# A second attention's masking order, and the order of work on its first input

## The edit

In the second attention, VectorE now masks both tiles of a pair, then inverts the first tile's sums, copies out both turned tiles of the batch before, and inverts the second's. The negated maximum is made with a `tensor_reduce` of one element per result in place of a `tensor_scalar` by -1. The addition of the output bias `xo_b` to `X` moves from ahead of the attention to the end of its first round. TensorE transposes the first half of the attention's input inside the second half of the perturbed expert's last matmul group, ScalarE copies it ahead of the second half's norm, and VectorE takes the first half's queries between the second half's statistics and its normalisation. In `keys_low`, eight chained instructions on the biases' keys become two, over a copy of the low halves (`blow`) that is made in the first step of the search.

```diff
--- before.py
+++ after.py
@@ -338,6 +338,7 @@
     nnext = sb("nnext", [P, 1])
     warm = sb("warm", [P, 1])
     bkey = sb("bkey", [P, 4, 8], U16)
+    blow = sb("blow", [P, 4, 8], U16)
     below = sb("below", [P, 4, 8])
     nbias = sb("nbias", [P, 1])
     signs = sb("signs", [P, 1])
@@ -593,7 +594,7 @@
         def ffn_in(name, w1, h):
             fm(name, w1, 2 * name[-1], FT, half[h])
 
-        def ffn_out(one, two, e, h, n_f, hid, w2, between=()):
+        def ffn_out(one, two, e, h, n_f, hid, w2, between=(), meanwhile=search):
             for f in range(n_f):
                 written(pe, (one, e, h, f))
             ps = claim(pe, (two, e, h)).rearrange("p (c n) -> p c n", c=2)
@@ -605,7 +606,7 @@
                     if j == 1 and k == 2 * n_f - 1:
                         ins.then_inc(filled((two, e, h)), 1)
                     if (j, k) in between:
-                        search()
+                        meanwhile()
 
         def attended(h):
             loaded("mo_w")
@@ -887,17 +888,20 @@
                     pe.wait_ge(S("w1_perturbed"), f + 1)
                 ffn_in(("c1", 1, h, f), c_w1[1], h)
         pe.wait_ge(S("w2_perturbed"), 4)
-        for h in range(NH):
-            ffn_out("c1", "c2", 1, h, 4, c_hid[1], c_w2[1])
-
-        loaded("xq_w", "xk_w", "xv_w")
-        for h in range(NH):
+
+        def d_turned_input(h):
             pe.wait_ge(S("d_z"), h + 1)
             to_fm("dT", h, Z)
-            written(pe, ("dT", h))
-            fm(("dq", h), d_wq, 0, FT, half[h])
-            if h == 0:
-                keys("d", d_wk, 0)
+
+        ffn_out("c1", "c2", 1, 0, 4, c_hid[1], c_w2[1])
+        ffn_out("c1", "c2", 1, 1, 4, c_hid[1], c_w2[1], [(1, 4)], lambda: d_turned_input(0))
+        loaded("xq_w", "xk_w", "xv_w")
+        written(pe, ("dT", 0))
+        fm(("dq", 0), d_wq, 0, FT, half[0])
+        keys("d", d_wk, 0)
+        d_turned_input(1)
+        written(pe, ("dT", 1))
+        fm(("dq", 1), d_wq, 0, FT, half[1])
         second_attention()
         loaded("xo_w")
         for h in range(NH):
@@ -1302,8 +1306,8 @@
         act.preload_act_table_set(TABLE)
 
         norm(0)
+        copy_fm(("dT", 0), FT[:, :, half[0]])
         norm(1)
-        copy_fm(("dT", 0), FT[:, :, half[0]])
         keys("d", "xk_b", 0)
         copy_fm(("dT", 1), FT[:, :, half[1]])
         second_attention()
@@ -1539,9 +1543,9 @@
                 link(dve.tensor_scalar(KEY[:, q, :], KEY[:, q, :], cand[:, q:q + 1], 65535.0, ALU.not_equal, ALU.mult))
                 link(dve.tensor_tensor(KEY[:, q, :], KEY[:, q, :], low_half[:, q, :], ALU.max))
                 link(dve.tensor_tensor(KEY[:, q + 2, :], low_half[:, q, :], other[:, q, :], ALU.max))
-            for q in range(4, 8):
-                link(dve.tensor_scalar(key(q, 1), key(q, 0), cand[:, q:q + 1], 65535.0, ALU.not_equal, ALU.mult))
-                link(dve.tensor_tensor(key(q, 1), key(q, 1), srcs[q].bitcast(U16)[:, 0::2], ALU.max))
+            link(dve.tensor_tensor(below[:], bkey[:], each(cand[:, 4:8], 8), ALU.not_equal))
+            link(dve.scalar_tensor_tensor(out=bkey[:], in0=below[:], scalar=65535.0, in1=blow[:], op0=ALU.mult,
+                                          op1=ALU.max))
             start_phase(NSTEP1)
             thr_bits = thr[:].bitcast(I32)[:, 0, :]
             dve.tensor_scalar(thr_bits, thr_bits, 16, None, ALU.logical_shift_left)
@@ -1565,6 +1569,12 @@
                 accept(s - 1)
             dve.wait_ge(S("smask_ready"), 3 * s + 1)
             dve.tensor_reduce(cnt[:, 4:8], below[:], AX.X, ALU.add)
+            if s == 0:
+                link(dve.memset(blow[:], 0))
+                for q in range(4):
+                    n = srcs[q + 4].shape[1]
+                    ins = dve.tensor_copy(blow[:, q, 0:n], srcs[q + 4].bitcast(U16)[:, 0::2])
+                link(ins)
 
         def search():
 
@@ -1692,8 +1702,9 @@
                         rany[:, b:b + 1], -3.0e38, ALU.add, ALU.max, rmx[:, b % 2, j:j + 1])
                 ins.then_inc(taken(("dS", b, s)), 1)
                 written(dve, ("dS", b, s))
-                dve.tensor_scalar(nmx[:, b % 2, 2 * s:2 * s + 2], rmx[:, b % 2, 2 * s:2 * s + 2], -1.0,
-                                  None, ALU.mult).then_inc(S("d_max"), 1)
+                dve.tensor_reduce(nmx[:, b % 2, 2 * s:2 * s + 2],
+                                  rmx[:, b % 2, 2 * s:2 * s + 2].rearrange("p (a o) -> p a o", o=1),
+                                  AX.X, ALU.max, negate=True).then_inc(S("d_max"), 1)
 
             def invert(b, s):
                 if b >= 2:
@@ -1710,17 +1721,20 @@
                 dve.tensor_copy(d_turned[b % 2][:, s, :], ps).then_inc(taken(("dPT", b, s)), 1)
 
             for i in range(NB + 2):
-                for s in range(4):
+                for s in (0, 2):
                     if i < NB:
                         masked(i, s)
-                        if s % 2:
-                            invert(i, s - 1)
+                        masked(i, s + 1)
+                        invert(i, s)
                     if 0 < i <= NB:
                         transposed(i - 1, s)
-                    if i < NB and s % 2:
-                        invert(i, s)
-                    if s == 1 and i > 1:
+                        transposed(i - 1, s + 1)
+                    if i < NB:
+                        invert(i, s + 1)
+                    if s == 0 and i > 1:
                         attended("d", i - 2, 14, "xv_b")
+                if i == 0:
+                    link(dve.tensor_tensor(X[:], X[:], over(row("xo_b"), 4), ALU.add))
                 if i in (1, 2):
                     high_part(i - 1)
 
@@ -1913,8 +1927,6 @@
                                                in1=X[:, t, :], op0=ALU.mult, op1=ALU.add)
             ins.then_inc(taken(("c2", e, h)), 1)
             written(dve, ("c2", e, h))
-            if e:
-                norm_half(h, "d_z")
 
         search()
         add_expert(0, w_clean, 0)
@@ -1936,10 +1948,12 @@
         link(dve.tensor_reduce(rany[:], d_mask, AX.X, ALU.max))
         link(dve.tensor_scalar(rany[:], rany[:], 0.0, None, ALU.is_ge))
         add_expert(1, w_others, 0)
+        norm_half(0, "d_z")
         add_expert(1, w_others, 1)
-        for h in range(NH):
-            queries("dq", h, "xq_b", 0.25)
-        link(dve.tensor_tensor(X[:], X[:], over(row("xo_b"), 4), ALU.add))
+        statistics(1, X)
+        queries("dq", 0, "xq_b", 0.25)
+        normalise(1, X, Z, norms[0], "d_z")
+        queries("dq", 1, "xq_b", 0.25)
         second_attention()
         for h in range(NH):
             ps = finished(dve, ("dmo", h)).rearrange("p (c n) -> p c n", c=2)
```

## The program it belongs to

```python
# perturbed experts (L0_ffn)
a = abs(w); s = sort(a.ravel()); k = int(n * 0.05)
tier = where(a >= s[n - k], -1, where(a <= s[k - 1], 1, 0))
perturbed = w + 0.8 * w * tier
out = sum_e probs_e * (gelu(x @ W1_e + b1_e) @ W2_e + b2_e)
# second context attention (L1_xattn): 16 heads of 16, 64 queries, 256 keys
q, k, v = z @ Wq + bq, ctx @ Wk + bk, ctx @ Wv + bv
scores = (q @ k.T) / sqrt(16)
attn = softmax(where(mask == 0, -1e9, scores))
x = x + (attn @ v) @ Wo + bo
```

## Baseline

| what | before |
|---|---|
| median of 3 runs (lowest to highest) | 601.94 us (601.48 to 602.63) |
| the profiled execution: its time, its span | 601.87 us, 600.1 us |
| TensorE, VectorE, ScalarE, GpSimd busy | 533.2, 429.9, 288.3, 113.8 us |
| share of the chain that ended last: TensorE, VectorE, ScalarE | 63%, 24%, 7% |

### Its profile

How to read it: one execution, slowest core, us unless ns; L and a number is a source line. 1 busy time by engine, 2 the same in 40 slices (tenths; PEclk the granted TensorE clock), 3 DMA queues, 4 the chain that set the end, 5 groups by cost and what they waited for, 6 DMA issues and landing times.

```text
span 600.1 us, 12479 instructions
## 1 busy us (share of the span) xinstructions
PE 533.2 (89%) x4922; PEld 452.6 (75%) x4922; DVE 429.9 (72%) x1184; ACT 288.3 (48%) x587; POOL 113.8 (19%) x130
## 2 busy tenths in 40 slices
PE   5789999789899986999898898887899968999997
PEld 4678888678775865788686676665789968989987
DVE  3787788768885567565795588887698885786463
ACT  3246666532425864573340566664225312975550
POOL 0225543320010000000000476876000000000000
PEclk9969999779898987888998999998899989999999
DMA  8940000000020000300003600000020002223001
GB/s 286 414 171 3 1 2 3 3 0 1 2 71 1 2 2 0 91 2 2 2 1 151 269 2 1 2 1 2 1 72 2 2 2 71 71 75 135 1 2 37
DMA packets 8394, 29.35 MB, mean 49 GB/s; under 512 B 1808, under 2 KB 3472, under 8 KB 6032
## 3 DMA queue, kind: packets, MB, share of 16 engines
q1 hardware_dynamic: 8336, 28.55, 13.1%
HBM read 28.02 MB, written 0.52 MB: 48 GB/s over the span
## 4 chain that ended last, share of the span: by engine, by line
PE 63%; DVE 24%; ACT 7%; issue 5%; POOL 0%; DMA 0%; SPq 0%; DVEq 0%; ACTq 0%
PE psum L561 22%; PE psum L542 13%; PE psum L603 7%; DVE PR L1690 4%; DVE RC L1562 4%; PE psum L573 4%; PE psum L552 3%; PE psum L589 2%; PE psum L650 2%; ACT PR L1124 2%; PE psum L636 2%; PE psum L772 1%; ACT RC L1104 1%; DVE FT L1630 1%; PE psum L533 1%
## 5 line engine op out<-in xcount | busy, mean ns | idle before, releaser
L1104 ACT ACTIVATE RC<-BIG,nbias 128x2048 bf16<-128x2048 uint16 x31 | 62.0, 2000 | 31.6 <-DVE nbias L1510 28.0
L1562 DVE TENSOR_SCALAR RC<-BIG,cand 128x2048 bf16<-128x2048 uint16 x93 | 67.1, 777 | 0.0
L573 PEld LDWEIGHTS psum<-onesb,RC 128*128 128x128 bf16 x1488 | 43.4, 97 | 17.0 <-issue 9.8
L573 PE MATMUL psum<-onesb,RC 128*128 128x1 bf16 x1488 | 45.3, 164 | 8.5 <-DVE RC L1562 6.9
L2151 POOL TENSOR_SCALAR PR<-PR,rinv 128x256 f32<-128x256 f32 x48 | 45.5, 962 | 25.7 <-DVE rinv L1703 25.7
L1124 ACT ACTIVATE PR<-PR,nmx 128x256 f32<-128x256 f32 x64 | 32.0, 500 | 31.7 <-DVE nmx L1695 31.6
L2123 POOL TENSOR_SCALAR PR<-PR,rinv 128x256 f32<-128x256 f32 x32 | 32.6, 1030 | 50.4 <-DVE rinv L1652 50.4
L542 PE MATMUL psum<-FT,RA 128*128 128x256 f32 x112 | 32.2, 447 | 5.7 <-ACT FT L1093 5.7
L542 PE MATMUL psum<-CTX,RA 128*128 128x256 f32 x128 | 33.8, 410 | 2.0 <-DVE PT L1710 1.0
L542 PE MATMUL psum<-FT,RC 128*128 128x256 f32 x128 | 31.6, 401 | 3.6 <-DVE RC L1603 2.2
L1086 ACT ACTIVATE lnv<-mv,eps 128x2 f32<-128x2 f32 x20 | 5.9, 294 | 57.4 <-DVE mv L1415 57.4
(11 more groups left out here) (276 smaller groups left out, 1315.3 us busy)
## 6 DMA issues: line engine op xcount, KB each, us to landing
RA<-in_fw SPq DMA_DIRECT2D x8, 1024.0 KB, 4.7
RC<-in_ffn_w SPq DMA_DIRECT2D x2, 1024.0 KB, 11.3
RA<-in_lin_w SPq DMA_DIRECT2D x2, 1024.0 KB, 18.1
CTX<-in_ctx SPq DMA_DIRECT2D x1, 1792.0 KB, 15.9
rows<-in_rows SPq DMA_DIRECT2D x1, 1674.0 KB, 6.9
RB<-in_mask SPq DMA_DIRECT2D x2, 512.0 KB, 6.4
RC<-in_eq_w SPq DMA_DIRECT2D x1, 1024.0 KB, 4.7
RC<-in_ek_w SPq DMA_DIRECT2D x1, 1024.0 KB, 6.9
```

Of the source, the lines that this page charges most:

```text
L573: ins = pe.matmul(ps[:, q:q + 1], smask[:, q, i * P:(i + 1) * P], onesb[:], start=(i == 0), stop=(i == 15))
L1104: act.activation(smask[:, 0, :], KEY[:, 0, :], ACT.Sign, bias=nbias[:], accum_out=signs[:])\
L1562: dve.tensor_scalar(smask[:, q, :], key(q, phase), cand[:, q:q + 1], None, ALU.is_lt)\
```

## Timing with the edit

The edit saved 1.0% of the run time.

| | before | after |
|---|---|---|
| median (lowest to highest) | 601.87 us (601.48 to 602.63), 4 runs | 588.98 us (586.22 to 591.37), 4 runs |
| the profiled execution: its time, its span | 601.87 us, 600.1 us | 589.21 us, 587.4 us |
| ratio of after to before, 95% interval | | 0.9895 (0.9846 to 0.9944) |

What follows compares the result with a forecast made beforehand. VectorE was taken to pace the second attention, with TensorE close behind limiting the gain. Attention 4.6, input 4.4 and key rebuild 0.7 us sum to 9.7 us, so 592.2 us, between 588.0 and 597.0.

Steps and rivals of the forecast that it cites:

- The exclusion of VectorE and GpSimd: Second attention: scalar negations wait for GpSimd tensor-tensor operations, 11.2 us for 32 against 5.4 us running freely; a reduction should not wait.
- The tile order: Second attention: with both tiles masked first, the second's exponentials run under the two copies, removing most of VectorE's 9.6 us idle.
- the way to a slower kernel that the prediction named: Second attention: turned copies behind two masks hold TensorE up to 0.9 us in each of 16 pairs, about 607 us; slower 0.06.
- The ceiling by TensorE's idle time: Second attention: VectorE could save about 12 us, but TensorE can gain little more than its 4.6 us idle before the scores.
- The input: Ahead of the attention: 2.65 us wait, 1.22 us bias addition and a little of the slow projection go, 4.4 us in all.
- a little: First projection ahead of the attention, 3.24 us: only a little of its slowness counted within the 4.4 us.
- The key rebuild: Rebuilding of bias keys: eight chained instructions, about 1.9 us, become two; half of the 1.4 us saved counted, 0.7 us.

## Review

### Why the prediction was right in its time and wrong in two of its steps

The forecast was 592.2 us, from 588.0 to 597.0 us; measured were 588.98 us. **The main cause of the gain is two independent pieces of the change: the row maximum's negation no longer waits for GpSimd (5.6 to 5.9 us in two pairs of kernels that differ in nothing else), and the attention's first half starts without a gap on TensorE (6.0 us at the first mask, about 5 us net).** The rest of the change brought nothing that can be seen. That the forecast gain of 9.7 us lies so near the 10 us that the traces give to the change is partly luck: the input gave 1.6 us more at the first mask than forecast, the key rebuild 0.7 us less, and the attention's part came out at its forecast only because the new input and the new tile order took back 1.4 us of what the reduction gave.

**The exclusion of VectorE and GpSimd: right.** The claim was that the scalar negation waits while a GpSimd tensor-tensor operation runs, and that a reduction would not. With nothing changed but that line, the stretch from the first to the last mask went from 75.32 to 69.46 us. The same line makes 70.33 or 75.91 us with the new input and the old tile order, all four at a granted clock of 1.00. With the line put back in the changed kernel it went from 70.86 to 75.98 us, there at a clock of 0.96. The reduction's own speed is not the reason: it takes 0.155 us beside 0.169 us for a negation that nothing holds up, under 0.5 us in all 32. With the scalar form kept and only GpSimd's eight subtractions moved out of the way it was 71.34 us, and the 32 negations took 6.0 us instead of 10.7 us. In the trace of the kernel before, seven negations overlap a subtraction, and each ends 0.02 to 0.03 us after it, as here:

```profile
386.99 1.28 POOL L2170 TENSOR_TENSOR RC_r<-RC,RB_r 128x512 fp32r<-128x512 f32 x1
...
387.58 0.72 DVE L1695 TENSOR_SCALAR nmx<-rmx 128x2 f32<-128x2 f32 x1
```

In the Trainium skill, the page "SBUF — State Buffer", section "Who interferes with whom", says that VectorE's `tensor_scalar` can enter a mode that takes the port pair shared with GpSimd for the whole instruction, and that `tensor_reduce` on trn2 never contends; for GpSimd's subtractions these traces agree, with 0.72 us for the scalar form beside a subtraction and 0.15 us for the reduction inside one.

**The tile order: wrong.** The prediction counted on masking both tiles first to remove most of VectorE's 9.6 us of idle time ahead of the reciprocals. The idle time did fall, to 4.7 us, but it was not on the path. With the old order put back beside the reduction, the idle time was 9.2 us again and the stretch from the first to the last mask took 70.33 us, 0.5 us less than with the new order. Under the new order VectorE waits 5.0 us ahead of its masks instead of 0.4 us. The two copies of turned tiles now come behind two masks, and TensorE's idle time ahead of the scores, 1.9 us with the old order and the reduction, is 5.1 us with the new order. That is the way to a slower kernel that the prediction named, at up to 0.9 us in each of 16 pairs of tiles; it exists, at about 0.5 us in that stretch for all pairs together. The stretch does not show all of it: with the old order TensorE makes 120 of the turning matmuls before the last mask, and after the change eight fewer (window 332.14 to 403 us):

```profile
L624 PE MATMUL psum<-ident,PR 128*128 128x128 f32 x112 | 15.3, 277 | 0.9 <-POOL PR L2165 0.9
```

They fall into the drain, from the last mask to the first addition of the attention's projected output. It took 9.36 us after the change, and 8.83 us where only the input and the key rebuild were new, both at a granted clock of 1.00.

**The ceiling by TensorE's idle time: about the right size, from the wrong sum.** The prediction let the attention gain no more than TensorE's 4.6 us of idle time before the score matmuls. The stretch of the masks got 4.5 us shorter, which looks like a hit. But the reduction alone gained 5.9 us, while that idle time fell only from 4.6 to 1.9 us. The ceiling left out other waits of TensorE in the same stretch: 2.0 us before the key projections and 1.4 us before the transposes, which fell to 0.0 and 1.0 us.

**The input: right in kind, 1.6 us too small.** Forecast were 4.4 us. The stretch from the addition of the perturbed expert's second half to the first mask went from 13.95 to 7.92 us, in every run with the new input. Of the 6.0 us, 2.65 us are the gap on TensorE; 1.35 and 0.48 us are the two projections behind it, which ran at a granted clock below full speed after the gap (3.24 and 2.37 us, against 1.89 us each without it); most of the rest is the bias addition, for without it the first mask starts 1.06 us after VectorE takes up the second half's queries, instead of 2.04 us. The term that was too small is the clock: the prediction took "a little" of the slow projection, and it was all of it, in both projections. Some is given back: TensorE's transposes inside the expert's matmuls add 0.45 us there (31.13 to 31.58 us from the first instruction that perturbs the weights to the addition of the expert's second half), and the stretch of the masks takes 0.6 to 0.9 us longer with the new input (it now holds the bias addition, whose share was not separated). With the input changed and neither the reduction nor the tile order, the time from that first instruction to the last mask fell from 120.40 to 115.41 us, so 5.0 us net; with the reduction alone it fell by 5.85 us, to 114.55 us, and with both and the old tile order by 10.6 us, to 109.83 us. The two add, to within 0.3 us.

**The key rebuild: wrong, 0.7 us forecast and nothing gained.** Eight chained instructions became two and VectorE was done 1.4 us sooner, but its next step needs a count that ScalarE makes, and ScalarE was still busy with the feed-forward layer's outputs. The trace of the kernel before:

```profile
158.10 0.15 DVE L1576 TENSOR_SCALAR cnt<-signs 128x1 f32<-128x1 f32 x1 [0.70 <-ACT RC L1104]
```

VectorE's idle time before that instruction rose from 0.70 to 2.09 us: the 1.4 us went into the wait, all of it. From the first instruction of the whole rebuild to that count it is 13.01 us in both traces.

**The clock: not in the prediction.** From the first instruction that perturbs the weights to the last mask the profiled executions are 10.0 us apart (120.40 and 110.36 us), 1.7% and so slightly more than the 0.6 to 1.5% of the ratio's interval; the spans are 12.7 us apart. The drain is 1.5 us shorter after (10.85 against 9.36 us, at a granted clock of 0.69 against 1.00) and all that follows, the tail, 1.8 us (176.85 against 175.04 us), while the stretch ahead of it all is 0.6 us longer. The drain and the tail are not shown to be effects of the change: the kernel with the old attention and the new input drained in 8.83 us, and the tails of the other runs took 176.2 to 177.8 us. In the tail the clock stood at 0.50 from 429.2 to 432.6 us and from 490.6 to 497.4 us before, and after only from 477.5 to 484.4 us; 3.4 us less at half speed would make 1.7 us if TensorE sets the pace there, an estimate close to the 1.8 us. So the medians' 12.9 us hold about 10 us that the change explains, and some 3 us that it does not.

### What to carry to other kernels

When a tiny instruction shows a median of 0.17 us and a maximum over 1 us, look at what the neighbouring engine runs at that moment before touching the order of work: here one changed form of a 128x2 operation was worth more than a rewritten loop. Idle time of an engine is a gain only if the wait behind it ends last: the 9.6 us before the reciprocals and the 1.4 us saved in the key rebuild were both slack, and taking them away only moved the wait. Where single runs differ by more than the parts of a change, compare stretches between events of the trace and change one part at a time.

### What the runs showed of the hardware that was not expected

- The gap of TensorE cost more than its length. After 2.65 us of idling the next two groups of matmuls took 3.24 and 2.37 us; with no gap ahead of them 1.89 us each. Where the gap was put back they took 3.35 and 2.26 us. The granted clock over that stretch of the kernel before (323.13 to 337.08 us) was 0.88, a mix of the two levels, 1.2 and 2.4 GHz: the lower one from 326.8 to 330.2 us, under those two groups. It was 1.00 after.
- The granted clock also differs from run to run where the program is the same: from 240 to 288 us it was 0.86 before and after, and 0.93 in two of the experiments, whose first perturbing instruction came at 288.3 and 288.8 us instead of 292.0 and 292.6 us. Those 4 us are as large as either useful part of the change.
- Not every GpSimd operation holds the scalar negation up. In the kernel before one took 0.17 us at 406.21 us, in the middle of a scaling of a 128x256 tile that ran from 405.88 to 406.81 us; with the subtractions moved away one of 0.42 us ended, at 341.11 us, 0.02 us after such a scaling, and three of 0.27 to 0.28 us ended while one was still running. What tells them apart stays open.
